# Four lanes of a quaternion memory on one engine, with operands laid out by component

## The diff under test

VectorE makes the products of all four lanes, in two pairs, and conjugates the keys of each pair ahead of its second product. GpSimd makes none; instead it writes the two bias rows by component once. TensorE reads the key and value weights with a stride of four elements, so that PSUM is already by component and VectorE reads runs of 32. ScalarE writes the squares with a stride of four elements, so that VectorE sums four neighbours. ScalarE no longer copies lane 3's running sum out of PSUM. On TensorE the running sums of lanes 2 and 3 come after one lane's worth (three chunks) of the second part of the fold.

```diff
-                wkv = k.group["L1"][:, 0:2 * D]
+                wkv = k.group["L1"][:, 0:2 * D].rearrange("p (a q c) -> p a c q", a=2, c=4)
...
-                for j in (*L[0:2], last, *L[2:last]):
-                    if j == last:
-                        pe.wait_ge(S["bound_pool"], 1)
-                    else:
-                        pe.wait_ge(S["bound"], j + 1)
+                def memory_of(j):
+                    pe.wait_ge(S["bound"], j + 1)
...
+                memory_of(0)
+                memory_of(1)
                 pe.wait_ge(S["spaced"], 1)
-                folds(fold.vo_from, fold.chunks - LATE)
+                folds(fold.vo_from, fold.vo_from + fold.GROUPS)
+                memory_of(2)
+                memory_of(3)
+                folds(fold.vo_from + fold.GROUPS, fold.chunks - LATE)
...
-                    act.activation(sq[j][:, :, :], key[j][:, :, :], ACT.Square).then_inc(S["sq"], 1)
+                    act.activation(by_quaternion(sq[j]).rearrange("p n c -> p c n"), key[j][:, :, :], ACT.Square).then_inc(S["sq"], 1)
...
-                act.wait_ge(S["memory"], 3)
-                act.activation(val[last][:, :, :].rearrange("p c n -> p (c n)"), ps[last][:, 0, :],
-                               ACT.Copy).then_inc(S["memory_in"], 1)
...
-                    n[j] = c.mark(dve.tensor_reduce(n2[j][:, :], sq[j][:, :, :].rearrange("p c n -> p n c"), AX.X, ALU.add))
+                    n[j] = c.mark(dve.tensor_reduce(n2[j][:, :], by_quaternion(sq[j]), AX.X, ALU.add))
...
-                for j in (last, *front):
+                for j in L:
...
-                quaternion_product(dve, c, front[0:2], values, kq, prod, bound, S["bound"])
+                quaternion_product(dve, c, L[0:2], values, kq, prod, bound, S["bound"])
                 dve.wait_ge(S["bound"], 2)
-                quaternion_product(dve, c, front[2:], values, kq, prod, bound, S["bound"])
-                dve.wait_ge(S["bound"], len(front))
-                for j in front:
+                quaternion_product(dve, c, L[2:], values, kq, prod, bound, S["bound"])
+                for j in L[0:2]:
                     conjugate(dve, key[j]).then_inc(S["conjugated"], 1)
...
-                quaternion_product(dve, c, front[0:2], memory, kq, prod, bound, S["retrieved_dve"])
+                quaternion_product(dve, c, L[0:2], memory, kq, prod, bound, S["retrieved_dve"])
+                for j in L[2:]:
+                    conjugate(dve, key[j]).then_inc(S["conjugated"], 1)
...
-                quaternion_product(dve, c, front[2:], memory, kq, prod, bound, S["retrieved_dve"])
+                quaternion_product(dve, c, L[2:], memory, kq, prod, bound, S["retrieved_dve"])
...
+                for a, row in enumerate((w["bk1"], w["bv1"])):
+                    pool.tensor_copy(biases[:, a, :].rearrange("p (c q) -> p c q", c=4),
+                                     row.rearrange("p (q c) -> p c q", c=4)).then_inc(S["biases"], 1)
...
-                quaternion_product(pool, c, [last], {last: val[last][:, :, :]}, kq, pool_prod, bound, S["bound_pool"])
...
-                quaternion_product(pool, c, [last], {last: val[last][:, :, :]}, kq, pool_prod, bound, S["retrieved"])
```

More of the change, by code:

```diff
@@ L1834, in l1_quaternion @@
     NQ = NT * D // 4
-    S = k.signals("conjugated conjugated_pool retrieved_dve kv_ps key_in val_in sq norm2 root normed folding folded zeros spaced bound bound_pool retrieved memory memory_in n n_ps nT y "
+    S = k.signals("biases conjugated retrieved_dve kv_ps key_in val_in sq norm2 root normed folding folded zeros spaced bound memory n n_ps nT y "
                   "step pool_step" + LN_SIGNALS + TAIL_SIGNALS)
     last = len(L) - 1
-    front = L[0:last]
     with k.scratch():
@@ L1850, in l1_quaternion @@
         prod = [room("L1wo", 0), room("L1wo", 1)]
-        pool_prod = [room("L3", 0)] * 2
         nT = [v[:, :, :].rearrange("p c n -> p (c n)") for v in sq]
@@ L1862, in in_order, with by_quaternion @@
         def in_order(ap):
-            return ap.rearrange("p t (q c) -> p t c q", c=4)
+            return ap.rearrange("p t (c q) -> p t c q", c=4)
+        biases = k.tmp("kv_biases", [P, 2, D])
+        def by_quaternion(tile):
+            return tile[:, :, :].rearrange("p c n -> p (c n)").rearrange("p (n c) -> p n c", c=4)
         LATE = fold.GROUPS
@@ L1943, in keep @@
                         fold.keep(act, n, fold_bank(n)).then_inc(S["folded"], 1)
-                keep(0, fold.vo_from)
-                act.wait_ge(S["memory"], 3)
-                act.activation(val[last][:, :, :].rearrange("p c n -> p (c n)"), ps[last][:, 0, :],
-                               ACT.Copy).then_inc(S["memory_in"], 1)
-                keep(fold.vo_from, fold.chunks - LATE)
+                keep(0, fold.chunks - LATE)
                 for j in L:
@@ L1959, in _ @@
             def _(dve):
-                k.have(dve, "rows", "const")
+                k.have(dve, "const")
+                dve.wait_ge(S["biases"], 2)
                 c = Chain(dve, S["step"])
@@ L1965, in _ @@
                     kv = ps[j][:, 0:2, :].rearrange("p b (s kv n) -> p (b s) kv n", s=2, kv=2)
-                    dve.tensor_tensor(tiles(key[j][:, :, :]), in_order(kv[:, :, 0, :]), in_order(rep(w["bk1"], 1, NT)),
+                    dve.tensor_tensor(tiles(key[j][:, :, :]), in_order(kv[:, :, 0, :]), in_order(rep(biases[:, 0, :], 1, NT)),
                                       ALU.add).then_inc(S["key_in"], 1)
@@ L1969, in _ @@
                     kv = ps[j][:, 0:2, :].rearrange("p b (s kv n) -> p (b s) kv n", s=2, kv=2)
-                    dve.tensor_tensor(tiles(val[j][:, :, :]), in_order(kv[:, :, 1, :]), in_order(rep(w["bv1"], 1, NT)), ALU.add).then_inc(S["val_in"], 1)
+                    dve.tensor_tensor(tiles(val[j][:, :, :]), in_order(kv[:, :, 1, :]), in_order(rep(biases[:, 1, :], 1, NT)), ALU.add).then_inc(S["val_in"], 1)
                 for j in L:
                     dve.wait_ge(S["sq"], j + 1)
-                    n[j] = c.mark(dve.tensor_reduce(n2[j][:, :], sq[j][:, :, :].rearrange("p c n -> p n c"), AX.X, ALU.add))
+                    n[j] = c.mark(dve.tensor_reduce(n2[j][:, :], by_quaternion(sq[j]), AX.X, ALU.add))
                 for j in L:
@@ L1999, in _ @@
                 memory = [ps[j][:, 0, :].rearrange("p (c n) -> p c n", c=4) for j in L]
-                quaternion_product(dve, c, front[0:2], values, kq, prod, bound, S["bound"])
+                quaternion_product(dve, c, L[0:2], values, kq, prod, bound, S["bound"])
                 dve.wait_ge(S["bound"], 2)
-                quaternion_product(dve, c, front[2:], values, kq, prod, bound, S["bound"])
-                dve.wait_ge(S["bound"], len(front))
-                for j in front:
+                quaternion_product(dve, c, L[2:], values, kq, prod, bound, S["bound"])
+                for j in L[0:2]:
                     conjugate(dve, key[j]).then_inc(S["conjugated"], 1)
-                dve.wait_ge(S["conjugated"], len(front))
+                dve.wait_ge(S["conjugated"], 2)
                 dve.wait_ge(S["memory"], 2)
-                quaternion_product(dve, c, front[0:2], memory, kq, prod, bound, S["retrieved_dve"])
+                dve.wait_ge(S["bound"], len(L))
+                quaternion_product(dve, c, L[0:2], memory, kq, prod, bound, S["retrieved_dve"])
+                for j in L[2:]:
+                    conjugate(dve, key[j]).then_inc(S["conjugated"], 1)
+                dve.wait_ge(S["conjugated"], len(L))
                 dve.wait_ge(S["retrieved_dve"], 2)
                 dve.wait_ge(S["memory"], len(L))
-                quaternion_product(dve, c, front[2:], memory, kq, prod, bound, S["retrieved_dve"])
-                dve.wait_ge(S["retrieved_dve"], len(front))
-                dve.wait_ge(S["retrieved"], 1)
+                quaternion_product(dve, c, L[2:], memory, kq, prod, bound, S["retrieved_dve"])
+                dve.wait_ge(S["retrieved_dve"], len(L))
                 retrieved = lambda j, t: tiles(bound[j][:, :, :])[:, t]
@@ L2025, in _ @@
                 k.have(pool, "rows")
+                for a, row in enumerate((w["bk1"], w["bv1"])):
+                    pool.tensor_copy(biases[:, a, :].rearrange("p (c q) -> p c q", c=4),
+                                     row.rearrange("p (q c) -> p c q", c=4)).then_inc(S["biases"], 1)
                 c.link(pool.tensor_scalar(half_bias, half_bias, 0.5, None, ALU.mult))
                 tail.add_bias(pool)
-                pool.wait_ge(S["normed"], 1)
-                pool.wait_ge(S["val_in"], len(L))
-                kq = {last: key[last][:, :, :]}
-                quaternion_product(pool, c, [last], {last: val[last][:, :, :]}, kq, pool_prod, bound, S["bound_pool"])
[L2033 to L2036, removed]
-                quaternion_product(pool, c, [last], {last: val[last][:, :, :]}, kq, pool_prod, bound, S["retrieved"])
                 pool_layernorm(k, pool, S, st, L)
```

## What the kernel has to compute

```python
keys = (x @ Wk.T + bk).reshape(B, L, N_QUAT, 4)
knorm = jnp.linalg.norm(keys, axis=-1, keepdims=True)
keys = keys / jnp.maximum(knorm, NORM_EPS)
values = (x @ Wv.T + bv).reshape(B, L, N_QUAT, 4)
bound = quat_mul(values, keys)
memory = jnp.cumsum(bound, axis=1)
retrieved = quat_mul(memory, quat_conj(keys)).reshape(B, L, D)
retrieved = retrieved / jnp.sqrt(positions)[None, :, None]
mu = jnp.mean(retrieved, axis=-1, keepdims=True)
var = jnp.var(retrieved, axis=-1, keepdims=True)
normed = (retrieved - mu) / jnp.sqrt(var + LN_EPS) * ln_g + ln_b
return x + (normed @ Wo.T + bo)
```

## Baseline

| what | value |
|---|---|
| median of the runs | 901.85 us |
| profiled execution, its time | 901.03 us |
| span of its slowest core (all: 893.7 to 898.9) | 898.9 us |
| DVE busy / POOL busy over the span | 526.8 / 282.4 us |
| PE busy over the span | 678.3 us |
| first key addition begins (DVE) | 233.94 us |
| first products of lanes 0 and 1 (DVE) | 262.89 to 274.25 us |
| second products of lanes 0 and 1 (DVE) | 281.37 to 296.01 us |
| layernorm statistics begin (DVE) | 300.76 us |
| VectorE's idle time from 241 to 305 us | 1.48 us, waiting for the running sums |

### One profiled run, no edit

How to read it: one execution, slowest core, us unless ns; L and a number is a source line. 1 busy time by engine, 2 the same in 40 slices (tenths; PEclk the granted TensorE clock), 3 DMA queues, 4 the chain that set the end, 5 groups by cost and what they waited for, 6 DMA issues and landing times. The chain is left out here.

```text
span 898.9 us, 11069 instructions; the slowest of 8 cores (893.7 to 898.9 us)
## 1 busy us (share of the span) xinstructions
PE 678.3 (75%) x3732; PEld 484.7 (54%) x3732; DVE 526.8 (59%) x1490; ACT 319.7 (36%) x734; POOL 282.4 (31%) x312
## 2 busy tenths in 40 slices
PE   3688988598788789996499564275797698489783
PEld 2465544486666755553489443253576466247551
DVE  1866451456599977774551479726544556472444
ACT  2434444343151257774023230032542122225332
POOL 1960110110354235552190249415000325300130
PEclk9978999699658999999599765586899599599675
DMA  8302100000000042000000140004100020100000
GB/s 191 117 0 70 26 1 0 2 1 0 1 0 1 1 160 86 1 1 1 0 1 1 47 141 0 0 1 118 22 1 1 19 61 31 30 1 3 1 0 6
DMA packets 14139, 25.72 MB, mean 29 GB/s; under 512 B 2964, under 2 KB 11060, under 8 KB 13060
## 3 DMA queue, kind: packets, MB, share of 16 engines
q1 hardware_dynamic: 13348, 23.50, 9.2%
q0 software_dynamic: 736, 1.53, 0.5%
HBM read 20.23 MB, written 2.68 MB: 25 GB/s over the span
## 5 line engine op out<-in xcount | busy, mean ns | idle before, releaser
L299 POOL TENSOR_TENSOR stats<-stats,minus_half 128x4 f32<-128x4 f32 (+2 forms) x45 | 43.3, 988 | 291.4 <-DVE stats L273 193.0
L2253 POOL TENSOR_TENSOR prob<-prob,inv 128x385 f32<-128x385 f32 (+1 forms) x48 | 41.8, 872 | 44.9 <-DVE inv L2233 44.8
L1201 DVE TENSOR_REDUCE nmax<-psum 128x4 f32<-128x308 f32 x64 | 28.8, 475 | 27.4 <-PE psum L1027 25.3
L2126 PE MATMUL psum<-QK,XT 128*128 128x385 f32 (+1 forms) x96 | 41.9, 525 | 1.8 <-POOL prob L2247 1.4
L2150 PE MATMUL psum<-pT,in_L2w 128*128 128x512 f32 (+1 forms) x80 | 40.4, 593 | 0.0
L1653 PE MATMUL psum<-h_parts,signs 128*128 128x512 f32 x160 | 39.4, 399 | 0.7 <-ACT XT L439 0.7
L1161 ACT ACTIVATE in_L2w<-psum 128x512 f32<-128x512 f32 (+1 forms) x48 | 28.0, 596 | 32.4 <-PE psum L1059 32.1
L2225 DVE TENSOR_REDUCE nmax<-psum 128x5 f32<-128x385 f32 (+1 forms) x48 | 27.8, 579 | 15.7 <-PE psum L2126 15.7
L1695 DVE SCALAR_TENSOR_TENSOR h_parts<-psum,h_parts 128x512 fp32r<-128x512 f32 x32 | 21.0, 686 | 23.7 <-ACT h_parts L1676 23.7
L1653 PEld LDWEIGHTS psum<-h_parts,signs 128*128 128x128 f32 x160 | 29.6, 188 | 8.1 <-ACT XT L439 1.0
L2136 PEld LDWEIGHTS psum<-in_const,prob 128*128 128x128 f32 x160 | 20.6, 144 | 23.9 <-issue 17.8
(11 more groups left out here) (636 smaller groups left out, 1911.2 us busy)
## 6 DMA issues: line engine op xcount, KB each, us to landing
in_L2w<-in_L2w_dram SPq DMA_DIRECT2D x2, 2048.0 KB, 12.8
query_parts<-q_half SPq DMA_DIRECT2D x32, 64.0 KB, 2.0
in_L1wi<-in_L1wi_dram SPq DMA_DIRECT2D x1, 2048.0 KB, 10.1
in_L1wo<-in_L1wo_dram SPq DMA_DIRECT2D x1, 2048.0 KB, 17.0
in_L1wi<-b_rows SPq DMA_DIRECT2D x1, 2048.0 KB, 9.3
in_L<-in_L_dram SPq DMA_DIRECT2D x1, 1988.0 KB, 12.3
in_L<-in_L_dram SPq DMA_DIRECT2D x1, 1280.0 KB, 19.6
in_L<-in_L_dram SPq DMA_DIRECT2D x1, 1028.0 KB, 14.3
```

Source lines behind the costliest of these rows:

```text
L299: pool.tensor_tensor(st[j][0:n_rows, 0:tiles, 9], st[j][0:n_rows, 0:tiles, 8], k.half[0:n_rows, 0:tiles], ALU.pow).then_inc(S["ln_rs"], 1)
L1201: dve.tensor_reduce(nmax[j % 2][:, t, HG * g:HG * g + HG], bank(n % 2)[:, 0:SC].rearrange("p (h n) -> p h n", n=CTX), AX.X, ALU.max, negat ...
L2126: pe.matmul(scored(u), XT[j][:, t * P:(t + 1) * P], QK[:, FIRST[hg]:FIRST[hg + 1], j, :], start=True, stop=True).then_inc(S["scores"], 1)
L2253: pool.tensor_tensor(prob[u % R], prob[u % R], rep(inv[u % R], 2, CTX), ALU.mult).then_inc(S["norm"], 1)
```

## On the chip

New time over old: 0.9947, so faster.

The kernel after takes 896.28 us (median of 7 runs, 894.71 to 915.09) against 901.85 us (median of 7 runs, 899.28 to 921.26): the ratio is 0.9947, 95% interval 0.9936 to 0.9958, a gain of about half a per cent. The highest of the two ranges are runs in which the cores of one die were held at a lower clock; the ratio leaves them out. The profiled execution took 895.64 us, its slowest core a span of 893.7 us (all: 885.4 to 893.7), against 901.03 us and 898.9 us before.

What follows compares the result with a forecast made beforehand. The prediction took VectorE to bound the stage from 241 to 305 us: 9.7 us added, 12.6 + 3 + 1 removed, about 7 us net ahead of the layernorm that later stages wait for, so 894.5 us, range 889 to 901.

Steps and rivals of the forecast that it cites:

- Slowing by GpSimd: VectorE's key multiplications, additions and first product pair: slowed whenever GpSimd works beside it; removing that returns about 12.6 us.
- Lane 3 on VectorE: VectorE's quaternion products: lane 3's two products add 9.4 us at 4.7 us each, and a conjugation 0.3.
- The wait for the running sums: VectorE ahead of the second products: removing its wait for TensorE's running sums gives up to 1 us.
- the whole move of the products: Lane 3's products from GpSimd to VectorE: 9.7 us added, 12.6 of slowing and 1 of waiting removed.
- Reading in order on VectorE: VectorE's value additions, sums of squares and last key addition: shorter when read in order, 3 us together.
- TensorE's strided read: Key and value matmuls, strongest way to slower: strided weights double their 9.8 us, giving back 5 to 10 us; no separate chance.

## Afterwards

### Why the prediction was right, and which step of it failed

The forecast was 894.5 us with a range of 889 to 901, a gain within 2%; measured were 896.28 us. The time lies in the range. That the sum came out so near is partly luck: two errors offset each other. (The forecast's terms add up to 6.9 us of gain, which gives 895.0 and not 894.5.)

**Main cause.** The kernel became faster because GpSimd no longer makes quaternion products beside VectorE. The stage here is the quaternion memory, measured as the mean of the eight cores from GpSimd's last layernorm power ahead of it to its first one behind its residual sum. With the products moved, and nothing of the layout changed, the stage shrank from 90.3 to 83.8 us and the kernel to 0.9932 (0.9906 to 0.9958) of before. With the whole change and useless GpSimd products of the old size put back beside it, the stage rose from 85.4 to 100.1 us and the kernel to 1.0129 of before. With the layout part alone the kernel was slower, 1.0025 (1.0013 to 1.0038).

**Slowing by GpSimd: right, and sized a little low.** The forecast said that VectorE's instructions were slow because GpSimd worked beside them, worth 12.6 us. From the traces of the slowest cores: the four key multiplications went from 7.50 to 2.53 us, the first products (value by key) of lanes 0 and 1 from 11.39 to 8.55, their second products (running sum by key) from 14.68 to 8.43, together 14.1 us. Single instructions show it (count, shortest/median/longest in ns, of the kernel before; then GpSimd's second product of the kernel before):

```profile
L1994 DVE TENSOR_TENSOR key<-key,n x4: 684/950/5124, 255.4 to 261.6; 128x512 f32<-128x512 f32 x4
L1741 DVE TENSOR_TENSOR bound<-in_L1wo x12: 418/942/3352, 268.2 to 298.7; 128x256 f32<-128x256 f32 x12
```

```profile
284.20 4.65 POOL L1734 TENSOR_TENSOR in_L<-val,key 128x2048 f32<-128x2048 f32 x1 [12.25 <-ACT val L1948]
```

One key multiplication of 128x512 took 5.12 us and its quickest sister 0.68; one addition of 128x256 took 3.35 us, an undisturbed one 0.42. They have two inputs in SBUF. VectorE's instructions with one input in PSUM kept their time. The first key addition (233.94, 1.07 us) took as long as the three behind it although GpSimd's bias additions ran from 231.33 to 236.27, and the multiplications from PSUM took 2.28 to 2.29 us, also the one during which GpSimd's instruction of 284.20 began. By the Trainium skill, SBUF — State Buffer, Who interferes with whom, a DVE instruction with two SBUF inputs and a GpSimd instruction that reads SBUF hold each other off for a whole instruction, and one with a single SBUF input is not concerned; the trace agrees, with those 5.12 us on one side and 1.07 and 2.29 us on the other.

**Lane 3 on VectorE: right in kind, sized high.** Forecast 9.4 us for its two products, taken from a lane that ran alone (4.7 us). As the second of a pair it cost 3.71 and 3.83 us (8.43 against 4.72, 8.54 against 4.71), 7.5 together: in a pair eight additions followed one another in 2.77 us, where a lane alone took 1.56 us for four.

**The wait for the running sums: right, on the core that was read.** Its 1.48 us are gone; three other cores had about 1 us of it before and four had none. On the slowest cores the whole move of the products was forecast at -3.9 us (9.7 added, 12.6 and 1 removed) and measured at -7.6 (from the key multiplications to the layernorm statistics, 45.37 to 37.80 us).

**Reading in order on VectorE: right.** Forecast -3 us, measured -3.32, from the last key addition to the key multiplications.

**TensorE's strided read: the step that failed.** The sum gave it nothing and named it only as the strongest way to a slower kernel, with the 9.8 us of matmuls doubling. It happened by half: they took 14.76 us, and the last key addition came 4.95 us later, more than the 3.32 us that VectorE saved by the same layout. At the higher clock a lane's matmuls did double, from 1.73 to 3.6 us; the first lane ran mostly at the lower clock, where it took 3.9 us before and 4.1 after. With the weights copied once so that TensorE reads them packed, the matmuls took 9.63 us and the stage 81.4 us; with a stride of two elements 10.27 and 81.7. By the Trainium skill, SBUF — State Buffer, the note on cachelines, reads need at least two hits on a line of 16 bytes for the full rate; the traces agree, with 1.73, 1.8 and 3.6 us a lane at strides of 4, 8 and 16 bytes. The same note gives four fp32 elements as how far one can stride for free. Here a stride of four isn't free: that is the measured 3.6 us, and the measurement decides.

On the slowest cores the forecast thus missed by +4.95 us on TensorE, -3.7 on the products and -0.3 on the layout of VectorE's reads: from the first key and value matmul to the layernorm statistics the time fell by 5.9 us where the terms said 6.9. As the mean of the eight cores it fell by only 4.6 us (69.4 to 64.8): the other cores had waited less for the running sums before, and on some of them the key and value matmuls had taken as little as 8.75 us, so that the strided read cost them more. The ratio of 0.9947 is 4.8 us of the kernel.

What stays open: whether packed weights make the whole kernel faster than the change did. The stage gained 4.0 us, but 0.9924 (0.9902 to 0.9947) against 0.9947 (0.9936 to 0.9958), each against runs of the kernel before of its own, doesn't settle it, and on five of the eight cores of the profiled execution a later stretch at the lower clock took 4.1 us back. Why that clock falls in a later stage in some kernels and on some cores was not tested, nor whether the strided read's jump from one component to the next has a share in its cost beside the stride.

### What to carry to other kernels

An engine that is given a part of the work, here a quarter, can cost the other more than it takes off it: look for single instructions of one shape that take several times their quickest (5.12 and 0.68 us here), and at what the neighbour did at that moment. A layout change moves a stride from one engine to another; ask what the new reader makes of it at its full clock, and if the operand is small, copy it once in idle time (0.99 us here, for 4.0 us less in the stage) instead of reading it with a stride for every tile. When a stage is priced from parts, take the cost of one more lane from how it is interleaved, not from a lane that ran alone.

### What the runs showed of the hardware

- A moving operand read with a stride of 16 bytes between fp32 elements ran at nearly the same rate at both clocks: 4.1 us a lane with the clock mostly at 1.2 GHz (0.58) and 3.6 at 2.4 GHz, where the packed one took 3.9 (0.50) and 1.73. All 32 matmuls took 14.76 to 14.78 us on each of the eight cores after the change, though the higher clock came at different moments. At the lower clock such a stride looks nearly free.
- ScalarE's squares of 128x512 took 0.63 us written in order and 1.11 us written 16 bytes apart. It cost nothing here: the last of them ended at 246.98, and VectorE, busy with the value additions, began its sums at 248.13.
- On VectorE, 128x512 elements added from PSUM took 1.07 us with a stride of four and 0.69 in order; the sum over four elements took 1.00 us from four planes and 0.68 from neighbours.
- A core whose granted clock fell to 0.51 near the end of a late sublayer lost 4.1 us on the same instructions (85.6 us and not 81.5). In the three runs with a shorter stage than the change itself (packed weights, a stride of two, the products alone) the slowest core was among those that lost them, so that gains of a few microseconds should be read from the stage as well as from the total.
